# A scan kernel on one core: chunk 1 of the first layer summed by TensorE, and ranks by engine

## The edit

It adds a function `by_tensor`, true for chunk 0 and for (chunk, layer) = (1, 0). Where the kernel asked `c == 0` to decide who adds up, it asks `by_tensor(c, layer)`: TensorE adds up the 32 units of chunk 1's layer 0, GpSimd does not. The name of the bank of a sum gets the chunk. `by_pool` takes the layer as well, without another result. `skip0` gets a wait, since its sum no longer passes through GpSimd's wait for the same event.

The lanes are ranked by engine as well as by chunk, and the ranks are set anew. In the new table every lane has the same numbers on each of its engines. The planner's costs and shifts are set anew too.

```
+def by_tensor(c, layer):
+    return c == 0 or (c, layer) == (1, 0)
...
-def by_pool(c, k):
+def by_pool(c, layer, k):
     return c == 0 and k % 4 == 2
...
-    return "dve", sum(0.102 + 0.00106 * n for n in widths)
+    return "dve", sum(0.10 + 0.00103 * n for n in widths)
...
-    "scans": (-1.25, -1.35, -1.25, -0.9, -0.25, -1.1, -0.7, -0.1),
-    "weighs": (2.1, 1.75, 1.3, 1.05, 2.15, -0.4, 0.45, -0.9),
-    "adds": (-1.35, -0.75, -1.35, -0.1, 2.0, 1.25, 2.4, 2.55),
-    "first": (0.4, -1.4, -1.1, -1.15),
-    "second": (2.45, 1.9, 2.0, 2.7),
-    "scores": (1.55, 1.55, 2.5, 0.1),
-    "hidden": (2.7, 2.95, 1.8, 1.95),
-    "weighed": (2.7, 2.25, 2.7, 2.7),
...
+    "scans": {"dve": (-1.0, -1.4, -1.0, -1.35, -1.4, -1.4, -1.4, -1.4)},
+    "weighs": {"dve": (0.05, 1.95, -0.05, 0.2, 1.55, 1.9, -1.0, 1.0), ...},
+    "adds": {"pe": (3.0, 3.0, 3.0, 3.0, 2.85, 3.0, 2.75, 2.85), "pool": the same},
+    "first": {"pe": (-1.45, -1.5, -1.4, -0.5), ...},
+    "second": {"pe": (2.2, 2.9, 2.85, 2.9), ...},
+    "scores": {"pe": (0.3, 2.25, 2.8, -0.35), ...},
+    "hidden": {"pe": (2.75, 3.0, 2.6, -0.95), ...},
+    "weighed": {"dve": (2.5, 1.6, 2.35, 1.15), ...},
...
-    def bonus(self, stage):
-        return self.ranks[self.rank_of(*stage.run.args)]
+    def bonus(self, stage, engine):
+        return self.ranks[engine][self.rank_of(*stage.run.args)]
...
-            if c == 0 and n == 0:
-                yield Stage(run, (pe(size, size),), (("weigh", g),), (("add", g),), ("sum", layer, half), SCORES,
-                            ("y", 0, layer + half))
-            elif c == 0:
+            if by_tensor(c, layer) and n == 0:
+                yield Stage(run, (pe(size, size),), (("weigh", g),), (("add", g),), ("sum", c, layer, half), SCORES,
+                            ("y", c, layer + half))
+            elif by_tensor(c, layer):
                 yield Stage(run, (pe(size, size),), (("weigh", g),), (("add", g),))
...
-EARLIER = {'pe': 0.2, 'dve': 0.0, 'act': 0.6, 'pool': 0.0, 'sp': 1.3}
-PE_PACE = (262, 1.22), (500, 1.095), (750, 1.055), (1000, 1.02)
-SEEN = {'pe': 0.2, 'dve': 0.12, 'act': 0.12, 'pool': 0.12, 'sp': 0.0}
+EARLIER = {'pe': 0.1, 'dve': 0.0, 'act': 0.2, 'pool': 0.1, 'sp': 0.6}
+PE_PACE = (262, 1.24), (450, 1.1), (700, 1.03), (1000, 1.01)
+SEEN = {'pe': 0.25, 'dve': 0.14, 'act': 0.15, 'pool': 0.15, 'sp': 0.0}
...
         def sum_of(c, layer, half):
-            if c == 0:
-                return bank_of("sum", layer, half)[:, 0:PAIR * SIZES[0]].rearrange("p (a b) -> p a b", a=PAIR)
+            if by_tensor(c, layer):
+                return bank_of("sum", c, layer, half)[:, 0:PAIR * SIZES[c]].rearrange("p (a b) -> p a b", a=PAIR)
...
             def skip0(self, c):
                 wait_sum(e, c, 0, 0)
+                e.wait_ge(tok_mm, c - 1, 0)
```

More of the change, by code:

```diff
@@ L264 @@
+    "sums": {"pe": (1.8, 2.25, 3.0, 0.95), "dve": (1.8, 2.25, 3.0, 0.95), "pool": (1.8, 2.25, 3.0, 0.95),
+             "sp": (1.8, 2.25, 3.0, 0.95)},
 }
@@ L391, in slot_free @@
         bc, bl, bk = self.order[g - SLOTS]
-        return (("add", g - SLOTS + (1 if bc and bk % STATES[bl] == 0 else 0)),)
+        return (("add", g - SLOTS + (1 if not by_tensor(bc, bl) and bk % STATES[bl] == 0 else 0)),)
     def scans(self):
@@ L837, in weave @@
                 start = max(ready, clock[engine])
-                bonus = lane.bonus(stage)
+                bonus = lane.bonus(stage, engine)
                 key = (start - bonus * EARLIER[engine], -bonus, ready)
@@ L892, in __init__ @@
         self.carry_of = self.numbered(lambda c, layer, k: c < LAST)
-        self.add_of = self.numbered(lambda c, layer, k: c and k % STATES[layer])
-        self.sum_of = self.numbered(lambda c, layer, k: c == 0)
+        self.add_of = self.numbered(lambda c, layer, k: not by_tensor(c, layer) and k % STATES[layer])
+        self.sum_of = self.numbered(lambda c, layer, k: by_tensor(c, layer))
     def numbered(self, which):
@@ L1165, in wait_weighed @@
                 return
-            by_gpsimd = sum(by_pool(c, k) for c, _, k in plan.order[:g + 1])
+            by_gpsimd = sum(by_pool(*unit) for unit in plan.order[:g + 1])
             e.wait_value(weighed, g + 1 - by_gpsimd)
@@ L1437, in __init__ @@
                 self.e, self.matmul, self.transpose = e, e.engine.matmul, e.engine.transpose
-                self.free = {5 + i: (weighed, len(plan.order) - sum(by_pool(c, k) for c, _, k in plan.order)) for i in range(SCAN_BANKS)}
+                self.free = {5 + i: (weighed, len(plan.order) - sum(by_pool(*unit) for unit in plan.order)) for i in range(SCAN_BANKS)}
             def take_bank(self, i, sem, value):
@@ L1465, in add_up @@
             def add_up(self, g, c, layer, k):
-                if c:
+                if not by_tensor(c, layer):
                     return
@@ L1470, in add_up @@
                     signal_, i = (skipped1, PAIR * half + 1) if layer else (skipped0, KD - 1)
-                    self.take(("sum", layer, half), signal_, c, i)
+                    self.take(("sum", c, layer, half), signal_, c, i)
                 wait_weighed(e, g)
@@ L2037, in weigh @@
             def weigh(self, g, c, layer, k):
-                if by_pool(c, k):
+                if by_pool(c, layer, k):
                     return
@@ L2368, in weigh @@
             def weigh(self, g, c, layer, k):
-                if not by_pool(c, k):
+                if not by_pool(c, layer, k):
                     return
@@ L2379, in add_up @@
                 e, (half, n) = self.e, part_of(layer, k)
-                if c == 0 or n == 0:
+                if by_tensor(c, layer) or n == 0:
                     return
```

63 lines of the change are left out of this document (37 added, 26 removed).

## The program it belongs to

```
dA  = exp(delta_t[:, :, None] * A[None])
dBu = (delta_t * u_t)[:, :, None] * B_t[:, None, :]
h   = dA * h + dBu                       # 32 states per channel, 256 channels
y_t = einsum('bdn,bn->bd', h, C_t)       # the sum over the states
y   = y + u * D
```

## Where the time went without the edit

| | us |
|---|---|
| median of three runs | 1304.69 |
| the three runs | 1304.28 to 1306.47 |
| profiled execution | 1303.27 |
| its span | 1302.0 |
| TensorE busy | 1112.7 (85%) |
| VectorE busy | 970.8 (75%) |
| GpSimd busy | 639.4 (49%) |
| ScalarE busy | 624.2 (48%) |

### One profiled run, no edit

How to read it: one execution, slowest core, us unless ns; L and a number is a source line. 1 busy time by engine, 2 the same in 40 slices (tenths; PEclk the granted TensorE clock), 3 DMA queues, 4 the chain that set the end, 5 groups by cost and what they waited for, 6 DMA issues and landing times. The chain is left out here.

```text
span 1302.0 us, 16989 instructions
## 1 busy us (share of the span) xinstructions
PE 1112.7 (85%) x5224; PEld 873.5 (67%) x5224; DVE 970.8 (75%) x1749; ACT 624.2 (48%) x1641; POOL 639.4 (49%) x521
## 2 busy tenths in 40 slices
PE   4656356498896789979999998999999999999897
PEld 2445234376685678757777887787878877777686
DVE  4998999899999999999898367889544444444433
ACT  5554655466776443567765115666441133333210
POOL 3878587785796898478875114667100000000000
PEclk9978777699898899989999999999999999999899
DMA  3575343254365574437765353655336432331263
GB/s 105 145 236 169 127 124 129 82 161 115 123 193 176 183 220 145 130 109 216 201 191 172 95 172 118 205 180 183 109 130 197 159 124 91 110 109 61 86 200 103
DMA packets 105435, 191.55 MB, mean 147 GB/s; under 512 B 11648, under 2 KB 42368, under 8 KB 105088
## 3 DMA queue, kind: packets, MB, share of 16 engines
q1 hardware_dynamic: 91520, 177.42, 44.0%
q10 hardware_dynamic: 13824, 13.05, 3.1%
HBM read 176.33 MB, written 14.09 MB: 146 GB/s over the span
## 5 line engine op out<-in xcount | busy, mean ns | idle before, releaser
L2032 DVE TENSOR_TENSOR_SCAN scan_banks<-scan_banks,h_end,drive 128x256 f32<-128x256 f32 x480 | 336.1, 740 | 7.8 <-ACT scan_banks L1768 4.3
L2395 POOL TENSOR_TENSOR sum<-sum,state 128x512 f32<-128x512 f32 x174 | 223.8, 1286 | 54.6 <-DVE state L2044 51.0
L2351 POOL TENSOR_TENSOR drive<-w1T,bc_rows 128x512 f32<-128x512 f32 x128 | 163.3, 1281 | 59.5 <-DVE scan_banks L2032 40.8
L2398 POOL TENSOR_TENSOR stats_b<-stats_b,neg_half 128x2 f32<-128x2 f32 x12 | 8.3, 694 | 375.0 <-DVE stats_b L2196 202.5
L2351 POOL TENSOR_TENSOR drive<-w0T,bc_rows 128x512 f32<-128x512 f32 x128 | 165.0, 1297 | 43.4 <-DVE scan_banks L2032 28.9
L2204 DVE TENSOR_REDUCE soft<-score_banks 128x1 f32<-128x128 f32 (+5 forms) x124 | 91.6, 740 | 96.6 <-PE score_banks L1628 96.0
L2044 DVE TENSOR_TENSOR state<-scan_banks,bc_rows 128x512 f32<-128x512 f32 x240 | 161.2, 676 | 0.5
L1626 PE MATMUL score_banks<-kv,qT 128*128 128x512 f32 (+3 forms) x368 | 138.2, 489 | 0.0
L1940 ACT ACTIVATE probs<-score_banks,soft 128x128 f32<-128x128 f32 (+5 forms) x124 | 90.8, 734 | 96.4 <-DVE soft L2204 93.4
L1476 PE MATMUL score_banks<-state,ident 128*128 128x256 f32 x256 | 86.7, 487 | 56.1 <-DVE state L2044 34.2
L1454 PE MATMUL work_bank<-hT,streamed_w 128*128 128x256 f32 x504 | 122.7, 385 | 1.0 <-ACT probsT L1951 0.5
(11 more groups left out here) (214 smaller groups left out, 2111.3 us busy)
## 6 DMA issues: line engine op xcount, KB each, us to landing
bc_rows<-bc_rows SPq DMA_DIRECT2D x256, 256.0 KB, 3.5
streamed_w<-in_w_head SPq DMA_DIRECT2D x64, 384.0 KB, 5.0
expert_w<-in_w_moe SPq DMA_DIRECT2D x52, 384.0 KB, 3.9
kv_past<-kv ACTq DMA_DIRECT2D x48, 256.0 KB, 4.0
kv<-in_w_moe SPq DMA_DIRECT2D x32, 384.0 KB, 3.9
kv<-kv_past SPq DMA_DIRECT2D x16, 768.0 KB, 4.8
kv<-kv_past SPq DMA_DIRECT2D x16, 512.0 KB, 5.3
streamed_w<-in_w_moe SPq DMA_DIRECT2D x16, 384.0 KB, 3.5
```

The lines of the kernel that those rows point to most:

```text
L2032: done = e.engine.tensor_tensor_scan(states, decays, drive[g % len(drive)][:, i, 0:size], h_end[layer][:, n, kt:kt + 1], ALU.mult, ALU.add)
L2351: self.tt(drive[g % len(drive)][:, :, 0:size], w_of(layer, c)[:, PAIR * half:PAIR * (half + 1), 0:size], rows_of(g, c, 0), ALU.mult).then_ ...
L2395: self.tt(to, so_far, slot_of(c, layer, k), ALU.add).then_inc(added, 1)
```

## Timing with the edit

Faster: a run takes 0.65% less time than it did.

The changed kernel takes 1296.98 us (median of seven runs, 1293.42 to 1301.71) against 1304.81 for seven runs of the kernel before (1304.28 to 1306.47). The ratio is 0.9935, 95% interval [0.9917, 0.9953]: faster by 7.8 us, where 9.3 was forecast (1304.7 to 1295.4). The profiled execution took 1296.98 us, its span is 1295.7.

The account below looks back on a forecast made before the run. The bound was taken as TensorE's work plus its idle time. From 1303.3 us, direct terms of -2.3 and an order term of -7 gave 1294.0; plus 1.4, 1295.4 us, range 1280 to 1313.

Parts of the forecast that it names:

- a): GpSimd, 93 to 263 us: loses 31 adds, busy share falls to 0.55; gain 0.5 us (0 to 0.9).
- b): VectorE's softplus sums and similar instructions, 93 to 263 us: less contention with GpSimd; gain 1.6 us (0 to 5.4).
- c): Skip of chunk 1: reads its sum from PSUM, 0.87 us instead of 1.51; gain 0.65 us (0 to 0.65).
- d): TensorE before 263 us: 32 more units, 29 to 44 us, fit its idle time; loss 1.0 us (0 to 7).
- e): TensorE's clock, 93 to 263 us: higher level speeds the projection ending chunk 0's layer 1; gain 0.8 us (0 to 2.35).
- f): Score banks during layer 1 of chunk 0: second half waits for the first half's skip; loss 0.3 us (0 to 2).
- g): All five engines re-sorted by new ranks, shifts and costs: gain 7 us, between -25 and +18; the least certain term.
- 3 (GpSimd late for the weighing): Chunk 0's experts: weighing waits behind adds, TensorE behind it; slower, 1309 to 1316.4 us; chance 0.26 with its like.
- Rival 1: New order brings much more: idle time after 263 us falls by a third, 1277 us; chance 0.11.
- rival 2: Nothing to measure: adds were hidden, new order as good as old; 1302.4, up to 1307 us; chance 0.14.
- Rival 4: TensorE before 263 us: full clock is the whole gain, 1299 us; chance counted within the forecast's 0.49.
- The failed signs: Prediction wrong if heads of chunk 0 or 1 come later than 259 and 478 us, or idle after 263 grows.

Follow-up runs that it names:

- experiment 2: Kernel before with every list in its old order; only chunk 1's layer 0 is added up by TensorE, at GpSimd's places: 1302.22 us against 1304.18.
- (8): Changed kernel with every list kept, but GpSimd adds up chunk 1's layer 0 at the places of TensorE's matmuls: 1299.68 us, ratio 0.9956.
- (1): Changed kernel with GpSimd adding up chunk 1's layer 0 again, new ranks, costs and shifts kept, list planned anew: 1295.04 us, ratio 0.9928.
- pool_frozen: The run of (8): changed kernel's lists kept, GpSimd adding up chunk 1's layer 0 in TensorE's places: 1299.68 us.
- add_frozen: The run of experiment 2: old lists kept, TensorE adding up chunk 1's layer 0 in GpSimd's places: 1302.22 us, ratio 0.9980.
- add_ranked: Changed kernel with the old ranks, costs and shifts, except rank 3.0 for the adds of chunk 1's layer 0: 1328.62 us, ratio 1.0188.
- after_again: Changed kernel run again, unaltered, in a later session: 1295.32 us, ratio 0.9929 against the kernel before.
- sched_only: The run of (1): new order planned without the move, GpSimd adding up chunk 1's layer 0: 1295.04 us.
- 9: Kernel before with one rank changed, chunk 2's output projections from 2.55 to 1.3: 1298.64 us, ratio 0.9952.
- new_then_old: Kernel before, without the move, planned with new ranks, costs and shifts up to the planner's 800th us, old ones after: 1300.93 us, ratio 0.9971.
- pe_shift_zero: Kernel before with TensorE's shift per rank at 0 instead of 0.2 from the planner's 770th us on: 1300.73 us, ratio 0.9970.

## Review

### Why the prediction came out, step by step

The sum came out in both halves. Direct terms: -2.3 forecast, -2.0 measured in the old order (experiment 2) and some -2.7 in the new list (8). Order: -7 forecast, -5.0 measured for the list that the changed kernel runs (8), and -9.1 for the same numbers planned without the move (1). That 5.0+2.7 makes the 7.8 of the result proves nothing, since the two steps of experiment 8 lead from the one kernel to the other; that experiments 1, 2 and 8 give both parts their size does. What stood behind the terms was only partly right, and that the largest, -7, came near is luck: it was a choice between -25 and +18, and none of the places named for it is where the larger part of the gain lies.

- *a)* GpSimd's share 0.58 against 0.55. Confirmed; no gain of its own was isolated.
- *b)* Contention. In the old order it fell from 5.2 us (with 0.41 us for the least of line 2083's kind, which `pool_frozen` shows, not the 0.35 that I had guessed) to 0.9+0.9+1.0+0.3 = 3.1: -2.1 against -1.6 forecast. But by GpSimd's share it can't be reckoned: `pool_frozen` has 2.8 us at a share of 0.78, where the kernel before has 5.2 at 0.79. It depends on which instructions happen to meet, and the drives, which stay on GpSimd, are met as well as the adds (8). The scans kept their 739 ns, as forecast (734 in `add_frozen`, 739 after).
- *c)* The skip took 0.86 us, as forecast. The reason was half right. A sum in PSUM is not faster by itself, since with its sum in SBUF the skip takes 0.9 as well when it meets nothing; but the PSUM form kept its 0.85 beside a drive, and the SBUF form did not (8). The 1.51 was contention, and with a drive, not with one of the adds that moved. After the change the skip meets nothing (GpSimd's rows end at 257.17 and begin again at 259.25), so here the two reasons can't be told apart.
  The Trainium skill's rule that I had set beside the trace ("SBUF — State Buffer", "Who interferes with whom": two SBUF inputs contend, the later waits) covers this reading, too: by it the 1.51 needs a GpSimd instruction at the same time, and pairs of 1.56 and 0.69 us as in `pool_frozen` are what it gives. The trace agrees: the drive at 262.39 was 0.44 us old when the skip began, and the same holds for each of the long instructions counted in (8).
- *d)* The sums found room: 252 records in 76.7 us, so the second 32 units added 76.7-44.2 = 32.5 us of busy time, inside the 29 to 44 of the forecast. They cost TensorE's chain nothing that can be seen, since with them it comes earlier (2). The cost that shows is the other way round: in the old list the sums stood behind the chain's matmuls, and VectorE waited 4.9 us for slots, where d) and f) had together counted 1.3. The kernel after's list avoids it.
- *e)* The clock. The granted clock of 93 to 263 us rose in every trace with the move: 0.82 to 0.87 in six traces, against 0.73 to 0.79 in the eight without it. What the projection gets of it varies from execution to execution. With the move it took 3.72 us in four traces, 5.41 in `add_ranked` and 5.13 in `after_again`, on average 4.2; without it 3.72 in `sched_only` and 5.16 to 6.59 in the seven others, on average 5.7. So the gain is 1.5 us on average, where a third of 2.35, 0.8, was forecast. In `add_frozen` it was 2.25, most of the 3.4 us by which the heads came earlier there.
- *f)* Banks: `add_frozen` has 1.2 us of waiting for a score bank in front of a scan, against 1.3 before; nothing new.
- What I left out: the early gain is mostly given back. 3.4 us at 259 in the trace of `add_frozen`, 2.0 at the end.
- *g)* The size held, its places did not. I had bounded the order by TensorE's idle time after 263 us and looked at the waits of 3 to 9 us in the middle. Those changed hands: the wait for GpSimd's weighing fell from 9.3 us to 1.3, while that for the rms (`hn`) grew from 5.9 in one to 14.5 in three, and one of 6.0 for VectorE's product (`hh`) is new. Waits of TensorE in the kernel after, 262 to 720 us:
```profile
PE work_bank L1472 <- ACT hn L1900: 14.5, 3, 7.6
PE work_bank L1730 <- DVE hh L2321: 6.0, 1, 6.0
...
PE work_bank L1730 <- POOL hh L2431: 1.3, 1, 1.3
```
  The whole of the change by excess, before to after: up to 260 us 165.8 to 138.2+27.6 = 165.8, nothing; from 260 to 700 it fell by 1.5 us (91.8 to 90.3); from 700 to 1000 by 5.3, out of gaps of a quarter of a microsecond and less that the profile counts mostly as busy. The spans differ by 6.3 us.

Of the rivals, 3 (GpSimd late for the weighing) is refuted by the last row: that wait shrank. Rival 1 (-25) and rival 2 (nothing) are outside the interval. Rival 4, that the clock is all, is refuted by experiments 1 and 9, which gain 9.1 and 6.2 us without a higher clock (0.76 in the first stage in both).

The failed signs were "heads of chunk 0 or 1 later" and "idle time after 263 grows". Both happened. Heads that start later are harmless if TensorE has other work: by 720 us it had done 406.8 us of full-speed work other than sums before, 407.3 after; by 800 us 481.9 and 483.1; by 1000 us 670.0 and 676.8. That measure would have been the right one.

Open are: where exactly the early part's 3.8 us lie (in `new_then_old` the excess before 700 us is 2.3 us less than before), and what gained in `pe_shift_zero`.

### What to carry to other kernels

To price a move of work between engines in a kernel whose order is planned, keep the list and change only who runs the stage; planned anew with the old numbers the same move cost 79 us instead of bringing 2. Judge TensorE by the work done at full speed up to a time, from start to start of its records, since its busy share hides most of a wait of a quarter of a microsecond, while idle time before the weight loads, and a group's mean above its least, show it. Where a matmul's input comes through another engine, try it one product later: here the one rank that did so was worth 6 us. And don't read a term of 2 us from one execution: the same list gave a projection of 3.72 and of 5.13 us.

### What was not expected of the hardware

- A small wait that repeats is worth as much as a large one: 15 projections with gaps of 0.25 and 0.10 us made 5.6 us between 700 and 1000, and the matmuls' own idle time showed 1.3+0.3 = 1.6 of them.
- TensorE's granted clock in 93 to 263 us is 0.73 to 0.79 with the adds on GpSimd, in any order (eight traces), and 0.82 to 0.87 with them on TensorE, where the gaps between chain steps are filled with sums (six traces). For a single group of matmuls that is no promise: the 16 records of the projection took 5.13 us with the sums in `after_again` and 3.72 without them in `sched_only`.
- A VectorE instruction of 512 elements with two SBUF operands took 0.69 us when no instruction of GpSimd was under way at its start, and 1.56 to 1.64 when one was. A scan with its decays in PSUM took 734 to 739 ns on average whether GpSimd was busy 0.57 or 0.79 of the time.
